# Second attention pass of a graph network: one-hots for two tiles at a time instead of eight

**Profiler page.** The page is one execution under the profiler, slowest core; times in us unless marked ns, Lnnn a source line. Parts: engine busy times, 40 slices in busy tenths (PEclk is TensorE's granted clock), DMA queues, the critical chain, the costliest instruction groups (busy, mean ns, idle before and its releaser), DMA issues. The chain is left out here.

```text
span 10022.0 us, 247727 instructions
## 1 busy us (share of the span) xinstructions
PE 8198.8 (82%) x70331; PEld 6041.6 (60%) x70331; DVE 7331.0 (73%) x17605; ACT 2881.4 (29%) x9379; POOL 6670.6 (67%) x7166
## 2 busy tenths in 40 slices
PE   6888886999899976699958885887886787888587
PEld 5888884776333324577735554775554675555477
DVE  7999995776899977677745557865556884555786
ACT  0222220110566640011113333423333342333342
POOL 1777775776666650177737775977776895777596
PEclk9555557999565557799979998989998997999898
DMA  1111112111333330012124441004443002444100
GB/s 10 12 12 11 12 11 56 29 29 23 80 77 77 77 103 0 7 29 29 29 63 105 108 105 40 26 20 101 105 108 82 22 26 55 106 105 108 37 26 21
DMA packets 1014626, 521.46 MB, mean 52 GB/s; under 512 B 729255, under 2 KB 959937, under 8 KB 1013536
## 3 DMA queue, kind: packets, MB, share of 16 engines
q1 hardware_dynamic: 846850, 442.02, 16.6%
q0 software_dynamic: 160544, 78.50, 6.0%
q10 hardware_dynamic: 7166, 0.08, 0.2%
HBM read 452.17 MB, written 66.85 MB: 52 GB/s over the span
## 5 line engine op out<-in xcount | busy, mean ns | idle before, releaser
L1537 POOL DMA_INDIRECT xs<-node_table,idx x2142 | 2095.9, 979 | 999.9 <-issue 663.5
L1166 POOL DMA_INDIRECT xs<-node_table,idx x1224 | 1213.5, 991 | 1024.6 <-ACT idx L1176 618.9
L1894 POOL TENSOR_TENSOR peak<-alpha,xs_again 128x256 f32<-128x256 f32 x2142 | 1520.5, 745 | 222.3 <-ACT alpha L1915 214.4
L1959 PE MATMUL acc<-peak 128*128 128x128 f32 x9792 | 1333.7, 287 | 200.4 <-DVE sums L1981 181.7
L1959 PEld LDWEIGHTS acc<-peak 128*128 128x128 f32 x9792 | 1197.7, 192 | 332.2 <-DVE sums L1981 287.0
L543 POOL DMA_INDIRECT records_by_destination<-recd_in,row_in x800 | 975.4, 1219 | 349.2 <-issue 229.1
L1614 DVE SCALAR_TENSOR_TENSOR far_masked<-far_srcb,block_of,far_found 128x128 f32<-128x128 f16 (+1 forms) x2142 | 604.4, 341 | 772.2 <-PE far_found L1689 722.5
L983 POOL DMA_INDIRECT messages_by_source<-m_msgs,m_rows x816 | 795.5, 975 | 429.2 <-issue 242.3
L1981 DVE TENSOR_TENSOR sums<-sums,acc 128x256 f32 x2448 | 890.2, 413 | 250.8 <-PE acc L1959 246.6
L1298 DVE SCALAR_TENSOR_TENSOR masked<-srcb,block_of,found 128x256 f32<-128x256 f16 (+1 forms) x1428 | 575.3, 473 | 342.5 <-PE found L1214 342.5
L905 ACT ACTIVATE m_prod<-m_yb,m_recs 128x32 f32<-128x32 f32 x3264 | 694.8, 317 | 423.6 <-DVE m_msgs L949 370.6
(11 more groups left out here) (278 smaller groups left out, 14942.6 us busy)
## 6 DMA issues: line engine op xcount, KB each, us to landing
locb<-loc_rows SPq DMA_DIRECT2D x306, 512.0 KB
xs<-node_table,idx POOLq DMA_INDIRECT x3366
m_locb<-loc_rows SPq DMA_DIRECT2D x102, 512.0 KB
xwin<-node_table SPq DMA_DIRECT2D x2448, 16.0 KB
xs_again<-gathered SPq DMA_DIRECT2D x306, 128.0 KB, 2.0
gathered<-xs SPq DMA_DIRECT2D x306, 112.0 KB
srcb<-src_rows SPq DMA_DIRECT2D x408, 64.0 KB, 2.8
far_srcb<-src_rows SPq DMA_DIRECT2D x612, 32.0 KB
```

Of the source, the lines that this page charges most:

```text
L1166: pool.indirect_dma_start(out=xs[:, h, D * u:D * u + D], out_offset=None, in_=htab, in_offset=bass.IndirectOffsetOnAxis(ap=idx[:, h, u:u + ...
L1537: pool.indirect_dma_start(out=xs[:, h, D * u:D * u + D], out_offset=None, in_=htab, in_offset=bass.IndirectOffsetOnAxis(ap=idx[:, h, u:u + ...
L1894: pool.tensor_tensor(W[:, h, v, :].rearrange("p (k f) -> p k f", f=D), alpha[:, h, at:at + HEADS].unsqueeze(2).to_broadcast([P, HEADS, D]) ...
L1959: last = pe.matmul(acc[:, u % 4, P * k:P * k + P], W[:, h, u, P * k:P * k + P], hot[:, h, u, :], start=True, stop=True)
```

**Starting point.**

| | before |
|---|---|
| time, median of 3 | 10014.47 us |
| the profiled execution's own time | 10023.81 us |
| its span | 10022.0 us |
| granted TensorE clock, mean | 0.831 |
| busy, whole span: PE / DVE / POOL / ACT | 8198.8 / 7331.0 / 6670.6 / 2881.4 us |
| second pass, first layer, 6179 to 6697 us (518 us): PE / DVE / POOL / ACT | 448.48 / 430.10 / 506.94 / 215.01 us |
| one-hots of the pass, line 1987 | 306 operations, 1215 to 1679 ns, median 1378 |
| products on GpSimd, line 1894 | 2142 operations, median 612 ns |
| additions on VectorE, line 1981 | 2448 operations, median 411 ns |

**Computes.**

```python
e = jax.nn.leaky_relu(xl[src] + xr[dst], 0.2)
logits = jnp.einsum('ehc,hc->eh', e, att)
m = jax.ops.segment_max(logits, dst, num_segments=N_NODES)
p = jnp.exp(logits - m[dst])
denom = jax.ops.segment_sum(p, dst, num_segments=N_NODES)
alpha = p / denom[dst]
out = jax.ops.segment_sum(alpha[:, :, None] * xl[src], dst, num_segments=N_NODES)
```

**Change tried.** VectorE makes the one-hots of two tiles in one operation of 128x256, four such for a half, each placed before an addition with an odd place in the half, instead of one operation of 128x1024. TensorE waits for the pair's one-hots at every second tile. Ahead of the loop the first three pairs are made, where it was the first half.

```diff
--- before.py
+++ after.py
@@ -1947,9 +1947,10 @@
 
                         def products(j, turn_next):
                             for h in range(2):
-                                pe.wait_ge(s["hot_ready"], 2 * j + (h + 1))
                                 for u in range(HALF):
                                     tile = j * CHUNKS + (h * HALF + u)
+                                    if u % 2 == 0:
+                                        pe.wait_ge(s["hot_ready"], HALF * j + (STRIPS * h + u // 2 + 1))
                                     if u < HALF - 1:
                                         pe.wait_ge(s["w_ready"], 14 * j + (7 * h + u + 15))
                                     else:
@@ -1981,13 +1982,12 @@
                             dve.tensor_tensor(at, at, acc[:, u % 4, 0:2 * P].rearrange("p (k n) -> p k n", k=2),
                                               ALU.add).then_inc(s["part_added"], 1)
 
-                        def open_half(j, h):
-
-                            dve.wait_ge(s["part_ready"], 16 * j + (8 * h + 8))
+                        def open_two(j, h, u):
+                            dve.wait_ge(s["part_ready"], 16 * j + (8 * h + u + 2))
                             dve.tensor_tensor(
-                                hot[:, h, :, :], iota[:, :].unsqueeze(1).to_broadcast([P, HALF, P]),
-                                loc_full[:, bass.ds(j * CHUNKS + h * HALF, HALF)].unsqueeze(2
-                                    ).to_broadcast([P, HALF, P]),
+                                hot[:, h, u:u + 2, :], iota[:, :].unsqueeze(1).to_broadcast([P, 2, P]),
+                                loc_full[:, bass.ds(j * CHUNKS + (h * HALF + u), 2)].unsqueeze(2
+                                    ).to_broadcast([P, 2, P]),
                                 ALU.is_equal).then_inc(s["hot_ready"], 1)
 
                         def round_(j, more):
@@ -1999,11 +1999,12 @@
                                 ahead = t + LAG
                                 if ahead < CHUNKS or more:
                                     ja, (ha, ua) = j + ahead // CHUNKS, divmod(ahead % CHUNKS, HALF)
-                                    if ua == 0:
-                                        open_half(ja, ha)
+                                    if ua % 2 == 0:
+                                        open_two(ja, ha, ua)
                                 add(j, h, u, bases[u])
 
-                        open_half(0, 0)
+                        for u in range(0, LAG, 2):
+                            open_two(0, 0, u)
                         with dve.Fori(0, TPC - 1) as j:
                             round_(j, True)
                         round_(TPC - 1, False)
```

**Outcome.** The edit hardly moved the run time (+0.43%).

| | before | after |
|---|---|---|
| time, median of 5 runs each | 10014.47 us | 10059.97 us (10055.68 to 10061.27) |
| ratio, 95% interval | | 1.0043 (1.003 to 1.0057) |
| span of the profiled execution | 10022.0 us | 10059.5 us |
| granted TensorE clock, mean | 0.831 | 0.832 |
| busy, whole span, DVE | 7331.0 us | 7557.5 us |

The account below looks back on a forecast made before the run. VectorE was taken to set the pace: 10.0 - 0.4 (old wait) + 0.7 (small one-hots) + 1.0 (new waits) = 11.3 us a round. Booked at 1.15 us times 153, about 176 us more: 10190 us, range 10030 to 10340.

Parts of the forecast that it names:

- VectorE takes over from GpSimd as the engine that sets the pace: Second attention pass: GpSimd's share falls to about 9.4 us a round, while VectorE sets the pace at 11.3 us.
- VectorE full before the change: Second attention pass: VectorE's additions, two one-hots and 1.56 us of gaps together fill the round of 10.0 us.
- The step that failed: VectorE's gaps of 0.98 and 0.58 us a round hold register loads in its own order; the change leaves them.
- The waiting at the meetings: Eight small one-hots meeting GpSimd's products: 0.1 to 0.2 us each, 0.8 to 1.6 us a round, entered as 1.0.
- The small one-hot's undisturbed cost: On VectorE, 0.39 us each; eight cost 3.1 us where two large ones cost 2.4, so +0.7 us a round.
- the addition's: VectorE's 16 additions a round, about 0.355 us each, 5.7 us together, left as they are by the change.
- The prediction's sum: VectorE's round after the change: 10.0 - 0.4 + 0.7 + 1.0 = 11.3 us, with 1.15 us booked as likeliest increase.
- the packing: On VectorE, additions and small one-hots might pack better, making the round less than 11.3 us; no size given.
- The strongest way to the other side: Gaps are TensorE's lateness and close; GpSimd alone paces at 9.4 us a round, 9920 us; chance of faster 0.19.

**Why the prediction was right in its direction and wrong in its size.**

The main cause of the measured outcome, 10014.47 to 10059.97 us, is that a VectorE one-hot with both inputs in SBUF and a GpSimd product do not run at the same time: one waits for the other. The change made eight such meetings a round out of two. With the iota in PSUM, and nothing else in the loop changed, the kernel after took 9879.36 us, its one-hot 415 ns in place of 649. The kernel before in the same form took 9941.42 us, where it took 10025.45 us unchanged on the same chip. Without meetings the change would have gained 62 us; with them it loses 45.

The prediction was 10190 us, 176 us more than before, or 1.15 us in each of the 153 rounds. The measured increase is 45 us, 0.3 us a round.

- It said that the kernel would be slower, because VectorE takes over from GpSimd as the engine that sets the pace. That is right. GpSimd's idle time in 480 us of the pass rose from 1.9 to 38.8 us, VectorE's fell from 75.4 to 13.5. With the loads of the window starts into registers taken out of the loop (the sums then land in wrong windows), the kernel before did not become faster, while the kernel after became 29 us faster. It also called VectorE full before the change. That was too strong: the same run shows that VectorE's gaps before the change could go from where they were without any gain in time.
- The step that failed: VectorE stood idle twice a round, 0.98 us at the head of a round and 0.58 us at the head of its second half, 1.56 us together. The prediction said that these gaps "sit in its own order of work" and that the change leaves them. They are VectorE's own, with the register load in them: with the iota in PSUM and large one-hots they stayed at 0.98 and 0.57 us, and with the loads out of the loop the kernel after had no idle time at all. But they are no fixed price, and after the change 0.3 us of them is left. The load stands in VectorE's queue, and the rows show it running beside the engine's own work. Before the change only additions stood ahead of it. After the change a small one-hot stands one addition ahead of it as well, and the load runs while that one-hot runs or waits for GpSimd (in one round from 6304.3 us, beside the one-hot of 6304.26). The sizes bear this out. With small one-hots that do not wait, 0.33 us each, the gaps are 0.63 and 0.23 us, each shorter by about one of them. With one-hots that wait, 0.67 us start to start, they are 0.30 us and none. 1.27 us a round thus went away, 194 us over 153 rounds.
- The waiting at the meetings, estimated at 0.1 to 0.2 us for each one-hot and entered as 1.0 us a round: too small. The mean one-hot was 649 ns where the shortest take about 410, so 0.24 us at each and 1.9 us a round. It does not fall at random. Over most of a round one one-hot and two additions of VectorE take as long as two products of GpSimd, 1.33 us, so that one one-hot after another meets a product at the same point and waits 0.33 us. 836 of 1224 waited; the others fell in GpSimd's gaps, or came as a product ended.
- The small one-hot's undisturbed cost, put at 0.39 us, and the addition's, 0.355: they were 0.33 and about 0.335 us start to start after the change, which takes 8 x 0.06 + 16 x 0.02 = 0.8 us off the round. The 0.39 was worked out from a large one-hot of 1.19 us, taken as undisturbed; with the iota in PSUM the large one takes 1.13 to 1.14, and the same subtraction from that gives 0.33 to 0.34.
- Put together: 16 additions at 0.335 and eight one-hots at 0.33 are 8.0 us, the waits 1.9, the gap 0.3: 10.2 us, and the measured round is 10.27 in the first layer. The prediction's sum was 11.3, which is 1.3 us more than the 10.0 before; it booked 1.15 of them without saying why. The waiting was undersized by 0.9 us, the gaps oversized by 1.27 and the packing left out at 0.8. That these errors in part cancel, so that the result is no further off, is luck.
- The strongest way to the other side was that the gaps close and GpSimd alone paces at 9.4 us a round, 9920 us. The gaps did nearly close, though not because TensorE had been late. GpSimd did not pace, since the waits filled VectorE.

Of the waits' 1.9 us a round about 0.6 cost nothing, as they cover the register load: without them the gaps are 0.86 us, with them 0.3. The net price of the meetings after the change is therefore 10.27 - 8.97 = 1.3 us a round, against 10.00 - 9.43 = 0.57 before it (8.97 and 9.43 us are the rounds with the iota in PSUM).

**What to carry to other kernels.**

Before an operation of VectorE is split, look whether it has both its inputs in SBUF and a GpSimd operation that reads SBUF runs beside it. Here each piece could then pay a wait of its own, and about two in three did, as the pieces fell in step with the other engine. Moving one input to PSUM took the wait away on both engines, and was worth more (84 us in the large form, 189 in the small) than the split. A gap that holds a register load is not a constant: here it shrank by the length of the operation that came to stand queued ahead of the load.

**What the runs showed that was not expected.**

- The lock-step: one one-hot and two additions against two products, 1.33 us, over most of a round; the median of the one-hot was 743 ns in each of the three layers.
- Four small one-hots in a row took 2.68 us, about twice one large one, and splitting in one place cost 455 us. That a product of GpSimd slips in behind each small one-hot fits the 750 ns of one, but no run shows it by itself.
- The gaps of 0.98 and 0.58 us are put down to TensorE in the profile. In the trace of the kernel before only the load of 0.6 us that starts at 6304.1, right at the addition's end, speaks against it. The runs bear it out: the gaps are the same with GpSimd undisturbed, and with the loads out of the loop the kernel after has none.
